# One mask product per row half for a step's diagonals, and a minimum on the probabilities in steps 13 to 19

### What does this kernel compute?

```python
def layer(x, WQ, WK, WV, WO, kernel, input_scale, kernel_scale, bias):    # x: 2 x 1024 x 128, 16 heads of 8
    xn = _layernorm(x, axis=-1)
    Q, K, V = (heads(WQ), heads(WK), heads(WV))                # of xn
    score = jnp.einsum('bhqd,bhkd->bhqk', Q, K) / jnp.sqrt(8)
    score = score + mask                                       # -inf above the diagonal
    score = score - jnp.max(score, axis=-1, keepdims=True)
    score = jnp.exp(score)
    score = score / jnp.sum(score, axis=-1, keepdims=True)
    out = jnp.einsum('bhqk,bhkd->bhqd', score, V)
    out = out.transpose(0, 2, 1, 3).reshape(B, S, E)
    return x + out @ WO + fp8_dense(xn, kernel, bias)
```

### Which lines change?

In the units A, the mask products of a bank with two diagonal tiles become one for each head, over both tiles. In the steps, the four heads' scores are laid out with one slot of 256 columns for each head, instead of tile by tile, and one mask product for each half of the rows covers all diagonals of the step. In steps 13 to 19 there is no mask product: after the exponential, VectorE takes the minimum of the diagonal tiles in SBUF and a constant (0 where the key is masked, 3e38 elsewhere), and the value products wait for it.

```diff
@@ -93,7 +93,7 @@

 CONSTS = {}
 _at = 0
-for _name, _width in (("eye", 128), ("heads", J // 2)):
+for _name, _width in (("eye", 128), ("heads", J // 2), ("most", STRIP)):
     CONSTS[_name] = slice(_at, _at + _width)
     _at += _width
 NCONST = _at
@@ -113,6 +113,11 @@
 NSTEP = len(STEPS)


+MASKED_LATE = range(13, 20)
+
+PAIR = 256
+
+
 def width(tile):

     return SQ - STRIP * tile
@@ -123,12 +128,12 @@
     pieces, at = [], 0
     for t in STEPS[step]:
         pieces.append((at, t))
-        at += 2 * width(t)
+        at += width(t)
     return pieces


-def step_width(step):
-    return 2 * sum(width(t) for t in STEPS[step])
+def head_width(step):
+    return sum(width(t) for t in STEPS[step])


 def plan():
@@ -258,6 +263,7 @@
         scores_ready = sem("scores_ready")
         probs_ready = sem("probs_ready")
         probs_free = sem("probs_free")
+        probs_masked = sem("probs_masked")
         out_free = sem("out_free")
         out_turned = sem("out_turned")
         sums_ready = sem("sums_ready")
@@ -487,12 +493,13 @@
                         act.activation(raw[:, g, t * 128:(t + 1) * 128], ps_out[:, t * 128:(t + 1) * 128], ACT.Copy).then_inc(out_free, 1)

             def exponentiate(n):
-                used = step_width(n % NSTEP)
+                used = head_width(n % NSTEP)
                 act.wait_ge(scores_ready, n + 1)
                 if n >= P_RING:
                     act.wait_ge(probs_free, n - P_RING + 1)
-                act.activation(probs[:, n % P_RING, :].rearrange("p (b c) -> p b c", b=2)[:, :, 0:used],
-                               ps_scores[:, n % S_RING, :, 0:used], ACT.Exp, scale=SCALE).then_inc(probs_ready, 1)
+                act.activation(probs[:, n % P_RING, :].rearrange("p (n c) -> p n c", n=J)[:, :, 0:used],
+                               ps_scores[:, n % S_RING, :, :].rearrange("p b (a c) -> p (b a) c", a=2)[:, :, 0:used], ACT.Exp,
+                               scale=SCALE).then_inc(probs_ready, 1)


             for op in PLAN:
@@ -600,8 +607,24 @@
                 dve.tensor_tensor(max_parts[:, g, :, MAX_ROWS[2]], max_rest[:, g, :], max_parts[:, g, :, MAX_ROWS[1]], ALU.subtract).then_inc(max_ready, 1)


+            def mask_probs(n):
+                pieces = len(STEPS[n % NSTEP])
+                apart = width(STEPS[n % NSTEP][0]) if pieces == 2 else STRIP
+                diagonals = probs[:, n % P_RING, :].rearrange("p (n c) -> p n c", n=J)[:, :, 0:pieces * apart].rearrange(
+                    "p n (u c) -> p n u c", u=pieces)[:, :, :, 0:STRIP]
+                most = const("most").unsqueeze(1).unsqueeze(1).broadcast_to([128, J, pieces, STRIP])
+                dve.wait_ge(probs_ready, n + 1)
+                dve.tensor_tensor(diagonals, diagonals, most, ALU.min).then_inc(probs_masked, 1)
+
             steps_left = []
-            for u, unit in enumerate(UNITS):
+            for unit in PLAN:
+                if unit[0] == "scores" and unit[1] - 1 in MASKED_LATE:
+                    mask_probs(unit[1] - 1)
+                if unit == ("values", NG * NSTEP - 1) and unit[1] in MASKED_LATE:
+                    mask_probs(unit[1])
+                if unit not in UNIT_AT:
+                    continue
+                u = UNIT_AT[unit]
                 g = unit[1]
                 bank = ps_a[:, u % A_RING, :]
                 if unit[0] != "A":
@@ -747,12 +770,15 @@
                             keys = tile_keys(2 * g + n % 2, first, tiles)[rows]
                         last = pe.matmul(bank[STRIP * n:STRIP * (n + 1), col:col + tiles * 128], queries, keys,
                                          start=(m == 0), stop=not masked and m == len(pieces) - 1, skip_group_check=True)
-                for col in masked:
-
+                count = len(masked)
+                if count:
+                    apart = masked[-1] - masked[0] if count == 2 else 128
                     for n in range(J):
                         rows = half_of(n)
-                        last = pe.matmul(bank[STRIP * n:STRIP * (n + 1), col:col + 128], strip_eye[rows, 0:STRIP], mask[rows, :],
-                                         start=False, stop=col == masked[-1], skip_group_check=True)
+                        diagonals = bank[STRIP * n:STRIP * (n + 1), masked[0]:masked[0] + count * 128] if apart == 128 else                             bank[STRIP * n:STRIP * (n + 1), :].rearrange("p (u c) -> p u c", u=2)[:, :, masked[0]:masked[0] + 128]
+                        last = pe.matmul(diagonals if apart > 128 else diagonals.rearrange("p (u c) -> p u c", u=count),
+                                         strip_eye[rows, 0:STRIP], mask[rows, :].unsqueeze(1).broadcast_to([HALF, count, 128]),
+                                         start=False, stop=True, skip_group_check=True)
                 last.then_inc(bank_ready, 1)

             def turn_max(g):
@@ -803,30 +829,36 @@
                 banks = ps_scores[:, n % S_RING, :, :]
                 for col, t in step_pieces(step):
                     for a in range(2):
-                        at = col + width(t) * a
+                        at = PAIR * a + col
                         for h in range(2):


                             rows = slice(HALF * h, HALF * (h + 1))
-                            pe.matmul(banks[:, h, at:at + width(t)], tile_keys(2 * g + a, t)[rows],
-                                      qz[rows, 2 * g + a, STRIP * t:SQ], start=(at == 0), stop=False, skip_group_check=True)
-                for col, t in step_pieces(step):
-                    for h in range(2):
-
-                        rows = slice(HALF * h, HALF * (h + 1))
-                        last = pe.matmul(banks[:, h, col:col + 2 * width(t)].rearrange("p (a q) -> p a q", a=2)[:, :, 0:STRIP],
-                                         mask[rows, :], strip_eye[rows, 0:2 * STRIP], start=False, stop=(t == STEPS[step][-1]),
-                                         skip_group_check=True)
+                            last = pe.matmul(banks[:, h, at:at + width(t)], tile_keys(2 * g + a, t)[rows],
+                                      qz[rows, 2 * g + a, STRIP * t:SQ], start=(at == 0),
+                                      stop=(n in MASKED_LATE and a == 1 and t == STEPS[step][-1]), skip_group_check=True)
+                pieces = len(STEPS[step])
+                apart = width(STEPS[step][0]) if pieces == 2 else STRIP
+                for h in range(2) if n not in MASKED_LATE else ():
+
+                    rows = slice(HALF * h, HALF * (h + 1))
+                    diagonals = banks[:, h, :].rearrange("p (a c) -> p a c", a=2)[:, :, 0:pieces * apart].rearrange(
+                        "p a (u c) -> p a u c", u=pieces)[:, :, :, 0:STRIP]
+                    last = pe.matmul(diagonals, mask[rows, :], strip_eye[rows, 0:2 * pieces * STRIP].rearrange(
+                        "p (a u c) -> p a u c", a=2, u=pieces), start=False, stop=True, skip_group_check=True)
                 last.then_inc(scores_ready, 1)

             def values(n):
                 g, step = divmod(n, NSTEP)
                 if step == 0 and g > 0:
                     pe.wait_ge(out_free, g)
-                pe.wait_ge(probs_ready, n + 1)
+                if n in MASKED_LATE:
+                    pe.wait_ge(probs_masked, n + 1 - MASKED_LATE[0])
+                else:
+                    pe.wait_ge(probs_ready, n + 1)
                 for col, t in step_pieces(step):
                     for j in range(J):
-                        at = C * (j % 2) + col + width(t) * (j // 2)
+                        at = C * (j % 2) + PAIR * (j // 2) + col
                         last = pe.matmul(ps_out[32 * j:32 * j + 32, STRIP * t:SQ], vr[:, t, VC * (J * g + j):VC * (J * g + j) + VW],
                                          probs[:, n % P_RING, at:at + width(t)], start=(t == 0), stop=(t == STEPS[-1][-1]),
                                          skip_group_check=True)
@@ -893,6 +925,7 @@


     c[:, CONSTS["heads"]] = p[:, None] % PAIRS == np.arange(J // 2)
+    c[:, CONSTS["most"]] = np.where(p[:, None] > SHARE * np.arange(STRIP) + share, 0, -MASKED)
     return c
```

### What does the profiler show before the change?

One profiled execution on the slowest core, in us unless ns is written; L12 is line 12 of the kernel. 1 busy time (PEld: TensorE's weight loads), 2 busy tenths in 40 slices (PEclk: granted clock), 3 DMA queues, 4 the chain that ended last, 5 costly groups with the idle time before them and its releaser, 6 DMA issues.

```text
span 60.1 us, 2566 instructions; the slowest of 8 cores (58.9 to 60.1 us)
## 1 busy us (share of the span) xinstructions
PE 52.1 (87%) x952; PEld 27.8 (46%) x952; DVE 38.6 (64%) x119; ACT 32.7 (54%) x50; POOL 28.6 (48%) x43
## 2 busy tenths in 40 slices
PE   0999898599998999899999999599999999994720
PEld 0323255132233776557456474157665656651410
DVE  2619595858839568899998499964795712522230
ACT  0090129637081933759914789067699568972300
POOL 4999220473707687777786878875000040000000
PEclk9999999999999999999999999999999999999975
DMA  0296622048564973000000000000000000000002
GB/s 0 71 275 99 212 56 51 15 115 203 152 177 102 290 192 85 11 0 0 0 11 0 5 11 0 0 11 0 0 11 0 0 11 5 0 0 11 0 0 87
DMA packets 4460, 3.41 MB, mean 57 GB/s; under 512 B 992, under 2 KB 4192, under 8 KB 4448
## 3 DMA queue, kind: packets, MB, share of 16 engines
q1 hardware_dynamic: 3008, 1.97, 13.2%
q10 hardware_dynamic: 1440, 1.28, 8.0%
HBM read 1.15 MB, written 0.13 MB: 21 GB/s over the span
## 4 chain that ended last, share of the span: by engine, by line
PE 73%; DVE 8%; issue 6%; DMA 5%; ACT 2%; DVEq 0%; ACTq 0%
PE ps L748 21%; PE ps L830 19%; PE ps L811 10%; DMA xs<-xq 5%; PE ps L694 4%; PE ps L754 3%; PE ps L673 2%; PE ps L765 2%; DVE xn L288 2%; DVE stats L525 2%; PE ps L687 2%; PE ps L773 2%; PE ps L789 2%; PE ps L817 2%; PE ps L873 1%
## 5 line engine op out<-in xcount | busy, mean ns | idle before, releaser
L581 DVE TENSOR_REDUCE half_max<-ps 128x1 f32<-128x512 f32 (+1 forms) x32 | 19.7, 653 | 5.6 <-PE ps L754 4.3
L494 ACT ACTIVATE probs<-ps 128x1024 f32<-128x1024 f32 (+1 forms) x20 | 18.2, 938 | 6.7 <-PE ps L817 6.5
L830 PE MATMUL ps<-probs,vr 128*32 128x256 f32 (+7 forms) x256 | 12.1, 293 | 0.7 <-issue 0.6
L748 PE MATMUL ps<-qk,q_first 64*32 64x512 f32 (+3 forms) x96 | 7.6, 490 | 1.0 <-DVE qk L560 0.7
L748 PE MATMUL ps<-kr,qt 64*32 64x512 bf16 (+3 forms) x144 | 8.2, 330 | 0.1
L811 PE MATMUL ps<-qz,kr 64*128 64x256 bf16 (+7 forms) x128 | 7.4, 225 | 0.0
L663 PE MATMUL ps<-idle 128*128 128x512 bf16 x14 | 5.7, 595 | 1.6 <-DVE idle L514 1.6
L830 PEld LDWEIGHTS ps<-probs,vr 128*32 128x32 f32 x256 | 5.0, 109 | 3.5 <-issue 2.4
L387 POOL TENSOR_TENSOR rest<-qk,parts 128x512 f32<-128x512 f32 (+1 forms) x3 | 3.0, 1000 | 5.4 <-ACT parts L449 5.4
L754 PE MATMUL ps<-bits 64*32 64x128 bf16 x128 | 5.6, 216 | 0.0
L811 PEld LDWEIGHTS ps<-qz,kr 64*128 64x128 bf16 x128 | 3.1, 94 | 4.4 <-issue 4.0
(11 more groups left out here) (89 smaller groups left out, 73.1 us busy)
## 6 DMA issues: line engine op xcount, KB each, us to landing
kr<-parts SPq DMA_DIRECT2D x8, 128.0 KB, 3.2
kr<-parts ACTq DMA_DIRECT2D x4, 128.0 KB, 2.8
xs<-xk ACTq DMA_DIRECT2D x1, 256.0 KB, 3.5
w_sb<-w_in ACTq DMA_DIRECT2D x2, 128.0 KB, 5.9
xs<-xk SPq DMA_DIRECT2D x1, 256.0 KB, 6.0
qt<-parts SPq DMA_DIRECT2D x4, 64.0 KB, 2.0
xs<-xq SPq DMA_DIRECT2D x1, 128.0 KB, 3.2
qt<-parts ACTq DMA_DIRECT2D x2, 64.0 KB, 3.0
```

Source lines behind the costliest of these rows:

```text
L494: act.activation(probs[:, n % P_RING, :].rearrange("p (b c) -> p b c", b=2)[:, :, 0:used], ps_scores[:, n % S_RING, :, 0:used], ACT.Exp, s ...
L581: last = dve.tensor_reduce(flat[:, at:at + 1], bank[:, col:col + 128 * tiles], AX.X, ALU.max, negate=True)
L748: last = pe.matmul(bank[STRIP * n:STRIP * (n + 1), col:col + tiles * 128], queries, keys, start=(m == 0), stop=not masked and m == len(pie ...
L830: last = pe.matmul(ps_out[32 * j:32 * j + 32, STRIP * t:SQ], vr[:, t, VC * (J * g + j):VC * (J * g + j) + VW], probs[:, n % P_RING, at:at ...
```

### What were the times without the change?

| | |
|---|---|
| time, median of 3 runs | 63.04 us (61.86 to 63.05) |
| the profiled execution: its time, its span | 61.64 us, 60.1 us |
| TensorE busy | 52.1 us (87%) |
| VectorE busy | 38.6 us (64%) |
| ScalarE busy | 32.7 us (54%) |
| share of the chain that ended last: TensorE, VectorE, ScalarE | 73%, 8%, 2% |
| mask products for the maxima (L754) | 128 |
| mask products for the steps (L817) | 64 |

### What happened to the run time?

The kernel now needs 0.64% less time.

The changed kernel takes 61.59 us in the median of 22 runs, the one before 62.08 us in as many. The ratio is 0.9936 with a 95% interval of 0.9912 to 0.996: 0.4 us faster, small but real, where 0.4 us slower was forecast. (The time before at the head of this document is the median of the first three of those runs.) Here and in the experiments a time is the median of all runs, while a ratio compares only runs in the faster of the two states that the runs fall in, so a ratio can differ from the quotient of its two times.

What follows compares the result with a forecast made beforehand. TensorE was taken to set the pace from 20 to 54 us. A 0.7 us later start of step 17's value products less 0.33 us of removed products gave about +0.4 us, on runs of 61.6 to 63.0: 62.6 us, range 61.4 to 63.7.

Steps and rivals of the forecast that it cites:

- I put that merging at zero gain: Mask products on TensorE: one product over two diagonals streams the columns of two, so merging gains nothing.
- the strongest counterargument: Merged products save by count, 14 ns for each of 48 fewer, 0.7 us: about 61.3 us; over 2% faster had chance 0.10.
- Removing the products of steps 13 to 19: TensorE in steps 13 to 19: without the mask products, four times 0.06 and three times 0.03 us less, 0.33 us.
- The minima, about 0.4 us each: VectorE, between exponential and value product: seven minima at about 0.4 us each, most of them hidden.
- The wait ahead of step 17: Value products of step 17 start some 0.7 us late, since VectorE's minimum stands behind turned outputs and an addition.
- +0.7 - 0.33: Whole kernel: value products late by 0.7 us, less 0.33 us of products removed, about 0.4 us slower.

### Why was the prediction wrong?

- **The step that failed: "I put that merging at zero gain".** It took one product over two diagonals to be worth nothing, since it streams the same columns. The rows it went by could not tell columns from count, as four products of 64 columns and four of 128, on tiles of another shape, both took 0.06 us. The chain of the changed kernel does, and for the streaming the step was right: four merged products of 256 columns add 0.11 us, as eight of 128 columns did, and two of 128 columns 0.06 us, as four of 64 (`35.58 0.11 PE ps L779 x4` and `38.12 0.06 PE ps L847 x2`). Missing was the supply of instructions. In the kernel before, TensorE ran dry of code in the value products of step 6: a block of 256 instructions was done in 4.5 us and the next one wasn't there. This is the main cause of the measured outcome: those products took 1.32 us in the mean of the cores and 0.58 us after the change, 0.74 us less, on a kernel that became 0.4 us faster. The cores that stood still went on 1.35 to 1.54 us after the landing of a code packet, all eight alike. With the merged bank products alone the standstill went, 1.32 to 0.58 us; with the layout and the minima but no merging it stayed (1.35 us, median); with 32 waits that were long fulfilled put at the front it stopped TensorE at the same count of instructions, in the banks ahead of the values of step 6, which took 0.58 us. What merging did to the supply is shown only in part. The block ahead takes 4.68 us of work where it took 4.51 (means of the cores), and its next packet starts 2.00 us after the block's first instruction where it started 2.53 after. The second is the larger share, and the runs don't show its reason.
- **What the strongest counterargument said.** It let the merged products save by their count, 14 ns each for 48 products, 0.7 us, to about 61.3 us. The time (61.59) was near, but by luck: the gain is not a price for each product. The count acted at one boundary of 256 instructions, and in one bank: the ninth of group 0, where the score products are f32, went from 0.65 to 0.49 us, as it also did with the bank merging alone. The other two-diagonal banks kept their time.
- **Removing the products of steps 13 to 19: forecast 0.33 us, too large.** A step of two tiles got 0.06 us shorter (0.39 to 0.33 in step 18, for one) as the rows had said, but step 17 got 0.06 longer (0.52 to 0.58) and the turn of group 3 0.04, so that from step 13 to step 19 the stretch is 0.11 us shorter, 7.32 to 7.21.
- **The minima, about 0.4 us each: right for four of the seven.** 0.42 us for the four of 128x256 and 0.29 for the three of 128x128. The Trainium skill (VectorE: DVE Perf Modes, TRN2 errata) has (N+151)/0.96 ns for the add of an f32 tensor_tensor, an estimate of 424 ns for N = 256. The trace of the minima agrees with 420.
- **The wait ahead of step 17: right in place and nearly in size.** Forecast was 0.7 us, because VectorE reaches that minimum only behind the two units of turned outputs and the addition of the input. The unit ahead of the products went from 0.24 to 1.06 us, and the products of steps 17 and 18 behind it got 0.19 shorter, 0.63 us in all. With all merging and no minima the same stretch took 1.30 us, as before the change. The minima together with the products that they replace cost 0.26 us against that kernel (44.74 us from the first bank to the last product, against 44.48).
- **Given back later.** The banks up to step 13 are 0.19 us longer than before. With 0.74 us won, the next boundary of 256 instructions comes nearer to its packet: at the 1,468th instruction two cores of the changed kernel have gaps of 0.25 us, 1.36 and 1.57 us after a landing, and with all merging and no minima seven cores have such gaps, of 0.25 to 0.52 us. Three other cores lose 0.2 us in the values of step 7, where the 1,212th instruction now stands, 1.29 to 1.46 us after a landing: the wait at the old boundary is smaller and in other work, not gone on every core.

The sum of the prediction was +0.7 - 0.33. With the missed term in it, +0.63 - 0.11 - 0.74 - 0.16, it is -0.38 us, and the two stretches not yet named (-0.22 early, +0.21 late) cancel. Of the early part, 0.12 us is the last bank of group 1, where three cores of the kernel before had a gap of 0.35 us at the 700th recorded instruction, two blocks ahead of the 1,212th.

What stays open: why a packet starts 2.4 to 3.1 us after the first instruction of the block ahead of it at this place, and 1.8 to 2.3 us in the changed kernel. The runs show when the packets start and land, not what asks for them. Open too are the gaps that stand at a boundary but not 1.2 to 1.6 us after a landing. The three at the 700th instruction end 1.61 to 1.84 us after one, while another core with 1.68 has none. Two cores of the changed kernel have 0.31 us at the 956th, 2.05 and 2.14 us after.

### What carries over to other kernels?

When TensorE stops between two products that wait for nothing (a gap called "issue"), look at the packets of its instruction queue. If the gap stands at the same count of instructions on every core and ends about the same time after a packet has landed, 1.3 to 1.5 us here, take it for a wait for code, and test that by putting long fulfilled waits in front: a wait for code moves to other work. Fewer and larger products can then help even where they stream the same columns, and the gain comes at a boundary in the code, not where the products were cut. It can be lost again at the next one. And a helper on another engine's queue costs by what stands ahead of it there: of seven minima of 0.3 to 0.4 us only the one behind the turned outputs and an addition that wasn't urgent held up TensorE for long. No run moved that addition.

### What did the runs show of the hardware that was not expected?

- Code can arrive late at a pace of 256 recorded instructions in 4.5 us, and the pace alone doesn't decide. Two boundaries on, the kernel before did such a block in 4.2 to 4.3 us with no gap; its packet started 1.6 to 1.9 us after the block's first instruction and not 2.4 to 3.1. In the kernel before, the time from the landing of the packet to the first instruction that waited for it is 1.35 to 1.54 us on eight cores; with the layout and the minima but no merging 1.28 to 1.54 us on eight; with the code shifted by 32 instructions 1.22 to 1.46 us on seven.
- A standstill within a group of four products that share the array costs more than its gap: core 4 before had a gap of 0.15 us and a unit longer by 0.36 us, core 1 a gap of 0.97 us and one longer by 1.18.
- A fulfilled wait in TensorE's stream can be dear: with 96 of them in the changed kernel it took 70.69 us where the kernel before took 63.24. In the ninth bank of group 1 that is 0.09 us each (0.75 us for eight), in step 2 0.05 us each (0.20 us for four). It isn't a fixed price: steps 3, 8 and 11 and the last bank of group 0 took no longer in the median of the cores. The 32 put where TensorE had to wait for its input anyway cost nothing that the trace shows.
